# Next hop's rows split on GpSimd, and one pipeline of seven chunks between the two single sums

## The diff under test

Four things are edited.

1. In the ranking, the copy of the two side columns goes from DVE to ACT (`bring_sides`).
2. In `spmm`, POOL splits the next hop's rows instead of DVE, in two pieces after batches 4 and 5, and its three adds are spread over batches 1, 2 and 3. The split of the last group of a hop stays on DVE.
3. At the end of a hop ACT's queue issues the LATE store instead of SP's, and the first overflow gather of a hop stands behind batch 3 instead of batch 2.
4. All eight stages between the single sums become one stage, `between_sums`, with seven chunks of 14 blocks. PE treats two blocks at a time: one transpose gives 96 rows, and the weights are a 96 x 96 matrix with the 48 x 48 one twice on its diagonal. The work of PE is 14 jobs, `(0, c)` for the L2 product of chunk c and `(1, c)` for the L3 product. Each chunk of the result goes to the node table by itself, and POOL copies it to the accumulator. For the doubled matrices two more small loads and two memsets stand in the stage that loads the parameters.

```diff
-                    nc.vector.tensor_copy(weigh[u][:, :, P:KW], sides[:, bass.ds(g, 1), :, :].rearrange("p a k s -> p (a k) s")).then_inc(tiles_hot, 1)
...
-                    pe.wait_ge(tiles_hot, g * 2 + 2)
+                    pe.wait_ge(tiles_hot, g + 1)
+                    pe.wait_ge(sides_in, g + 1)
...
+                def bring_sides(g, u):
+                    nc.scalar.copy(weigh[u][:, :, P:KW], sides[:, bass.ds(g, 1), :, :].rearrange("p a k s -> p (a k) s")).then_inc(sides_in, 1)
...
-                keep_counts(0, 0)
-                keep_counts(1, 1)
+                bring_sides(0, 0)
+                bring_sides(1, 1)
+                for i in range(2):
+                    keep_counts(i, i)
+                    bring_sides(2 + i, i)
                 with act.Fori(0, NT4 - 1) as t:
                     for j in range(4):
                         keep_ranks(t * 4 + j, j % 2)
                         keep_counts(t * 4 + (j + 2), j % 2)
+                        bring_sides(t * 4 + (j + 4), j % 2)
...
                             fetch(h * NGRP + 1, 1, b)
-                            if h and b == 0:
-                                store(h, FIRST_TILE[LATE], NB, NGRP)
...
                             if enters and b == 3:
                                 move(h - 1, LATE, NGRP)
+                                act.wait_ge(ov_in, 16 * h * NGRP)
+                                act.sem_inc(move_seen, 1)
+                                act.dma_start(table_v[:, FIRST_TILE[LATE]:NB, :], accD[:, FIRST_TILE[LATE]:NB, :]).then_inc(x_stored, 16)
...
+                    def split_rest(g, d):
+                        cols = bass.ds(d * (QB4 * D), QB4 * D)
+                        pool.wait_ge(added_up, g * 3 + 6)
+                        pool.sem_inc(split_seen, 1)
+                        nc.gpsimd.tensor_tensor(next_rest[:, cols], accD_raw[:, cols], acc_top[:, cols], ALU.subtract).then_inc(next_resting, 1)
+
+                    def split_low(g, d):
+                        cols = bass.ds(d * (QB4 * D), QB4 * D)
+                        pool.wait_ge(next_resting, g + 1)
+                        pool.sem_inc(split_seen, 1)
+                        nc.gpsimd.tensor_tensor(next_low[:, cols], next_rest[:, cols], next_top[:, cols], ALU.subtract).then_inc(next_split, 1)
...
-                            if b == (2 if opens else 0):
+                            if b == (3 if opens else 0):
                                 gather_overflow(g, h if opens else 0)
-                            if not opens and b == 2:
-                                if h:
-                                    pool.wait_ge(x_moved, NBATCH * h)
-                                    pool.sem_inc(add_seen, 1)
-                                    pool.wait_ge(rest_moved, NBATCH * h)
-                                    pool.sem_inc(add_seen, 1)
-                                add_up(g - 1, d - 1, 0)
-                            if not opens and b == 3:
-                                add_up(g - 1, d - 1, 1)
-                                add_up(g - 1, d - 1, 2)
+                            if not opens and b == 1 and h:
+                                pool.wait_ge(x_moved, NBATCH * h)
+                                pool.sem_inc(add_seen, 1)
+                                pool.wait_ge(rest_moved, NBATCH * h)
+                                pool.sem_inc(add_seen, 1)
+                            if not opens and 1 <= b <= 3:
+                                add_up(g - 1, d - 1, b - 1)
+                            if not opens and h + 1 < hops and b == 4:
+                                split_rest(g - 1, d - 1)
+                            if not opens and h + 1 < hops and b == 5:
...
-                        if h + 1 < hops and (not isinstance(d, int) or d > 0):
-                            split_next(g - 1, d - 1)
...
-        steps(l2_mid)
-        node_linear(D, lambda b, n: tmp[:, bass.ds(b, n), :], L2_t, lambda b, n: f01[:, bass.ds(b, n), :])
...
-        node_linear(D, lambda b, n: xc[:, bass.ds(b, n), :], L3_s, lambda b, n: f01[:, bass.ds(b, n), :])
...
+        CB = 14
+        NCH = NB // CB
+        PAIRS = CB // 2
+        assert NB % CB == 0 and NCH > 4
+        JOBS = [(0, 0), (0, 1), (0, 2), (0, 3)]
+        for c in range(NCH):
+            JOBS.append((1, c))
+            if c + 4 < NCH:
+                JOBS.append((0, c + 4))
+        JOB_AT = {j: i for i, j in enumerate(JOBS)}
...
+                    def weigh_in(c):
+                        x_c = blocks(xc, c)
+                        done(nc.vector.tensor_tensor(blocks(accD, c), blocks(accD, c), wide_cols(c1, c), ALU.mult))
+                        link(nc.vector.tensor_tensor(blocks(tmp, c), x_c, wide_cols(no_edge, c), ALU.mult))
+                        nc.vector.tensor_tensor(blocks(tmp, c), blocks(tmp, c), blocks(accD, c), ALU.add).then_inc(given, 1)
+
+                    def centre(c):
+                        i = JOB_AT[0, c]
+                        dve.wait_ge(mapped, i + 1)
+                        for h, (lo, hi) in enumerate(halves):
+                            m = nc.vector.tensor_tensor(blocks(f01, c)[:, lo:hi, :], result(i, h), l2b_r[:, :].unsqueeze(1).broadcast_to([P, hi - lo, D]), ALU.add)
+                            m.then_inc(taken, 1)
+                        dve.wait_ge(taken, 2 * i + 2)
+                        link(nc.vector.scalar_tensor_tensor(blocks(f01, c), blocks(f01, c), 0.0, blocks(xc, c), ALU.max, ALU.add))
+                        link(nc.vector.tensor_reduce(node_cols(s1, c), blocks(f01, c), AX, ALU.add))
+                        link(nc.vector.tensor_scalar(node_cols(s1, c), node_cols(s1, c), 1.0 / D, None, ALU.mult))
+                        nc.vector.tensor_tensor(blocks(f01, c), blocks(f01, c), wide_cols(s1, c), ALU.subtract).then_inc(centred, 1)
+
+                    def spread(c):
+                        dve.wait_ge(squared, c + 1)
+                        link(nc.vector.tensor_reduce(node_cols(s2, c), blocks(tmp, c), AX, ALU.add))
+                        nc.vector.tensor_scalar(node_cols(s2, c), node_cols(s2, c), 1.0 / D, EPS, ALU.mult, ALU.add).then_inc(root_asked, 1)
+
+                    def scale(c):
+                        dve.wait_ge(root_done, c + 1)
+                        link(nc.vector.reciprocal(node_cols(s2, c), node_cols(s1, c)))
+                        nc.vector.tensor_tensor(blocks(xc, c), blocks(f01, c), wide_cols(s2, c), ALU.mult).then_inc(given, 1)
+
+                    def weigh_out(c):
+                        i = JOB_AT[1, c]
+                        dve.wait_ge(mapped, i + 1)
+                        for h, (lo, hi) in enumerate(halves):
+                            w = node_cols(c2, c)[:, lo:hi].unsqueeze(2).broadcast_to([P, hi - lo, D])
+                            nc.vector.tensor_tensor(blocks(f01, c)[:, lo:hi, :], result(i, h), w, ALU.mult).then_inc(taken, 1)
+
...
+                    weigh_in(0)
+                    weigh_in(1)
+                    for c in range(NCH + 3):
+                        if c + 2 < NCH:
+                            weigh_in(c + 2)
+                        if c < NCH:
+                            centre(c)
+                        if 1 <= c <= NCH:
+                            spread(c - 1)
+                        if 0 <= c - 3 < NCH:
+                            weigh_out(c - 3)
+                        if 1 <= c <= NCH:
+                            scale(c - 1)
...
+                    def keep(j):
+                        i = JOB_AT[j]
+                        act.wait_ge(turned, i + 1)
+                        if i >= 2:
+                            act.wait_ge(mapped, i - 1)
+                        nc.scalar.copy(turnedT[i % 2][:, 0:4 * P], banks[0:2 * D, 2 * (i % 2), 0:4 * P])
+                        nc.scalar.copy(turnedT[i % 2][:, 4 * P:PAIRS * P], banks[0:2 * D, 2 * (i % 2) + 1, 0:(PAIRS - 4) * P]).then_inc(kept, 1)
...
+                    keep((0, 0))
+                    keep((0, 1))
+                    keep((0, 2))
+                    square(0)
+                    for c in range(1, NCH + 1):
+                        if c + 2 < NCH:
+                            keep((0, c + 2))
+                        if c < NCH:
+                            square(c)
+                        root(c - 1)
+                        keep((1, c - 1))
...
+                    def turn(i):
+                        which, c = JOBS[i]
+                        at = (tmp, xc)[which]
+                        pe.wait_ge(given, i + 1)
+                        if i >= 2:
+                            pe.wait_ge(kept, i - 1)
+                        for k in range(PAIRS):
+                            b = c * CB + 2 * k
+                            m = nc.tensor.transpose(banks[0:2 * D, 2 * (i % 2) + k // 4, k % 4 * P:(k % 4 + 1) * P],
+                                                    at[:, b:b + 2, :].rearrange("p b f -> p (b f)"), ident[:, :])
```

(28 more changed lines are left out.)

177 lines of the change are left out of this document (77 added, 100 removed).

## The program it belongs to

```python
# L0: ten hops
def step(f, _):
    msg = f[src] * edge_weight[:, None]
    agg = segment_sum(msg, dst)
    return (1.0 - ALPHA) * agg + ALPHA * feat_0, None
# L1: an edge MLP, its messages summed at dst
# L2: one sum of neighbours, then a linear layer
agg = segment_sum(features[src] * ci[src][:, None], dst) * cj[:, None]
h = where(in_deg[:, None] > 0, agg, features)
out = relu(h @ W.T + b)
# L3: h = x @ W, one sum of neighbours, batch norm
h = x @ W
msg = h[src] * norm[:, None]
agg = segment_sum(msg, dst) + b
```

## Where the time went without the edit

| | |
|---|---|
| median of 3 runs | 9277.12 us (9276.87 to 9287.62) |
| the profiled execution, its own time | 9278.54 us |
| its span from first to last instruction | 9276.8 us |
| busy over the span | PE 84%, DVE 74%, ACT 44%, POOL 58% |
| mean granted clock of PE | 0.917 of 2.4 GHz |

### Its profile

How to read it: one execution, slowest core, us unless ns; L and a number is a source line. 1 busy time by engine, 2 the same in 40 slices (tenths; PEclk the granted TensorE clock), 3 DMA queues, 4 the chain that set the end, 5 groups by cost and what they waited for, 6 DMA issues and landing times. The chain is left out here.

```text
span 9276.8 us, 553347 instructions
## 1 busy us (share of the span) xinstructions
PE 7757.2 (84%) x229013; PEld 6502.3 (70%) x229013; DVE 6897.0 (74%) x13595; ACT 4054.9 (44%) x8996; POOL 5377.3 (58%) x5457
## 2 busy tenths in 40 slices
PE   4957757799999999999999999598999998598595
PEld 4956657788888888888888889344445444387494
DVE  6789878888888888888888888544444444586487
ACT  1249979733334333333333334244444444333142
POOL 2510000277777777777777777477777777375074
PEclk9999955699999999999999999799999999798597
DMA  5300055699999999999999999533323333196195
GB/s 83 97 24 0 0 182 223 241 302 304 304 302 304 301 300 301 301 302 303 303 300 302 304 302 317 157 78 77 78 77 79 80 77 77 41 312 214 60 323 165
DMA packets 573286, 1832.00 MB, mean 197 GB/s; under 512 B 215134, under 2 KB 276598, under 8 KB 571518
## 3 DMA queue, kind: packets, MB, share of 16 engines
q1 hardware_dynamic: 494078, 1777.39, 57.3%
q0 software_dynamic: 59776, 46.03, 4.2%
q10 hardware_dynamic: 19328, 7.36, 0.5%
HBM read 1667.65 MB, written 157.79 MB: 197 GB/s over the span
## 5 line engine op out<-in xcount | busy, mean ns | idle before, releaser
L1316 POOL TENSOR_TENSOR arena<-arena 128x768 bf16<-128x768 f32 (+2 forms) x1800 | 2746.0, 1526 | 1141.6 <-DVE arena L1386 1137.5
L1269 ACT CAST arena<-banks 128x384 bf16<-128x384 f32 (+1 forms) x3600 | 1745.6, 490 | 3002.9 <-DVE banks L1382 3000.2
L1418 PE MATMUL banks<-arena 128*128 128x48 bf16 x58800 | 2464.3, 183 | 4.3 <-issue 4.3
L1418 PEld LDWEIGHTS banks<-arena 128*128 128x128 fp8e4 x58800 | 2312.1, 95 | 47.1 <-issue 44.5
L1430 PE MATMUL banks<-arena 32*128 32x144 bf16 x118800 | 2203.3, 223 | 72.0 <-POOL arena L1316 52.4
L1418 PE MATMUL banks<-xc,arena 128*128 128x48 bf16 x24500 | 2029.5, 184 | 278.8 <-DVE arena L1386 231.6
L1418 PEld LDWEIGHTS banks<-xc,arena 128*128 128x128 fp8e4 x24500 | 1877.9, 95 | 410.6 <-issue 268.0
L1386 DVE TENSOR_TENSOR arena<-banks,arena 128x384 f32<-128x384 f32 (+1 forms) x3600 | 1925.0, 567 | 273.9 <-ACT arena L1269 129.8
L1382 DVE TENSOR_TENSOR banks<-banks,wslot 128x384 f32<-128x384 f32 (+1 forms) x3600 | 1872.9, 566 | 176.8 <-PE banks L1418 154.3
L1430 PEld LDWEIGHTS banks<-arena 32*128 32x128 bf16 x118800 | 1868.0, 93 | 166.5 <-POOL arena L1316 46.1
L1687 POOL DMA_INDIRECT f<-node_table,idx x1568 | 1564.4, 998 | 558.1 <-issue 467.8
(11 more groups left out here) (363 smaller groups left out, 10597.0 us busy)
## 6 DMA issues: line engine op xcount, KB each, us to landing
arena<-onehots SPq DMA_DIRECT2D x1200, 768.0 KB, 4.6
arena<-onehots SPq DMA_DIRECT2D x300, 864.0 KB, 4.8
arena<-onehots SPq DMA_DIRECT2D x300, 800.0 KB, 4.4
arena<-in_dst SPq DMA_DIRECT2D x195, 512.0 KB
onehots<-arena SPq DMA_DIRECT2D x100, 768.0 KB, 3.2
arena<-key_rows SPq DMA_DIRECT2D x196, 196.0 KB
f<-node_table,idx POOLq DMA_INDIRECT x1568
onehots<-arena SPq DMA_DIRECT2D x25, 864.0 KB, 3.5
```

The source lines that it names most:

```text
L1269: nc.scalar.copy(mp_high[:, b % 3, tiles, :], bank).then_inc(top_done, 1)
L1316: nc.gpsimd.tensor_tensor(mp_low[:, b % 3, 0:NTILE[b], :], mp_rest[:, b % 3, 0:NTILE[b], :], mp_mid[:, b % 3, 0:NTILE[b], :], ALU.subtract ...
L1418: m = nc.tensor.matmul(to, hot[:, i * P:(i + 1) * P], x_part, start=c == 0, stop=c == 2)
```

## Measured

Change in run time: -3.8%.

The changed kernel takes 8930.73 us (median of 4 runs, 8925.15 to 8931.59) against 9277.0 beside it (4 runs, 9273.92 to 9287.62): 0.9624, interval 0.9607 to 0.964. The profiled execution has a span of 8923.4 us against 9276.8. The forecast of 8954 is 23 us too high. That it came so near is in part luck: about 60 us gained that it doesn't have stand against 21 us lost in the ranking and 21 us that it counted on at the ends of the hops.

A forecast was written before the change was run, and what follows sets the result against it. PE was taken as nearly full in the hops, held each group by DVE's split, with no overlap between the single sums. 9278.5 - 149 - 25 - 151 + 2 = 8955.5, so 8954 us for a median; range 8905 to 9010.

The forecast's parts named there:

- The split in the hops, -149: Nine hops: without DVE's split on the path each group gains 0.72 us, 16.08 to 15.36; 149 us, bounds 0 and 228.
- The rival with POOL as the bound: Hops: POOL, 85% busy, becomes what PE waits for and half the gain goes; 9029 us, chance 0.11.
- the one on the slower side: Hops: POOL's two subtractions take 3 us each, groups 17.8 us, kernel slower than before at 9459 us; chance 0.02.
- excluded by hop ten: Hops: gaining 1.07 us per group, 228 us, if the 0.48 us idle also went; ruled out because hop ten kept it.
- The end of a hop, -25: Nine hop ends: reordered gather and late store on ACT gain 2.8 us each, 25 us; bounds 0 and 49.
- that chain: Hop end: store gates gather, row gates DVE's batch 5, next gather follows at 3033.2; mark about 1.4 us earlier.
- the 1.4 for the split that DVE drops: Hop end: DVE drops one 2.0 us split in the busiest group, of which 1.4 us per hop was counted.
- the rival with the DMA queue: Hops: rings refill later, groups after each end run at DMA's pace, 4 us lost per hop; 8990 us, chance 0.12.
- Between the single sums, -151: Stage between the single sums: new stage takes 97.5 us against 248.7 at 1.2 GHz; gain 151 us, bounds 131 and 166.
- The excluding pair: Between the single sums: POOL's copies and DVE's two-input SBUF instructions exclude each other; 10 us later if taken in full.
- The ranking, 0 with bounds -24 and +33: Ranking steps: ACT's wait for PE's counts hides the moved copy; 0 taken, bounds 24 us gained and 33 lost.
- The small terms: 1 us lost for two more loads and memsets, 1 us lost for the later first gather of a single sum.

## Afterwards

### Why the prediction was right, and where it was not

- **The split in the hops, -149: right in size, and the steps are shown.** At the old place of the PE loop the group went from 16.08 to 15.36, exactly the step forecast, with one wait for POOL in 3300 us. POOL's halves cost 0.51 us, not 0.60. The rival with POOL as the bound was not seen (POOL busy 828 of 1000 us, six waits of 1.9 us together), nor the one on the slower side.
- **"0.48 us that waited for nothing the profile shows, which I take for the loop's own branch", and a further gain "excluded by hop ten": this step failed.** The idle time is no constant of the loop. It was 0.22 us in all hops of the changed kernel, and the other 0.26 went, but for two hops, with the place of the loop in PE's instruction list. The trace of before could have said it: the single sums run the same loop at other places, and their marks were 15.09 us apart with 0.21 of idle time:

```profile
8257.19 0.18 PE L1418 MATMUL banks<-f,arena 128*128 128x48 bf16 x1 [0.21 <-issue]
8272.28 0.18 PE L1418 MATMUL banks<-f,arena 128*128 128x48 bf16 x1 [0.21 <-issue]
```

  It was worth about 60 us (61 by the medians, 57 in the hops), which the forecast doesn't have.
- **The end of a hop, -25: failed.** The waits moved as forecast and nothing was gained (8930.43 against 8930.73 with the end undone). I had written that the store still gates the gather and the row still gates batch 5, and should have let that chain decide: its 1.4 us, and the 1.4 for the split that DVE drops, did not appear. The ends gained 0.4 us each by the trace. Part of it may be the rival with the DMA queue: PE's waits for fetches were 17.1 us (6 waits) from 2000 to 5490 us before and are 34.9 (11 waits) now, though at the ends alone, 2 us per hop. They don't come from the edits at the end: up to 5200 us they are 31.3 us here and 31.9 with the end undone.
- **Between the single sums, -151: the build-up was right, the end 11 us too long** (8 to 9 by the other traces that have the whole change). Iterations 0 to 6 took 13.4, 8.5, 9.1, 9.8, 11.1, 7.0 and 7.2 us against 13.8, 9.0, 10.3, 12.4, 12.4, 7, 7; the drain 14.0 against 16.7; what follows 3.8 against 6. Iterations 3 and 4, where I let PE's chain at 1.2 GHz decide, and the drain make 6.6 of the 11. The clock can explain only part of it: it was 0.75 in iteration 3 (8362 to 8372 us), but 0.50 throughout iteration 4 and 0.50 in the drain up to 8405 us. So the chain itself was sized too long, and no run parts the two. The excluding pair did cost DVE: three instructions of `scale` of 1.33 instead of 0.86 us, 1.4 us in all, not 10, since the other four copies fell, nearly whole, into times in which DVE stood idle. A copy took 0.75 us, not 1.47. By the rule of the Trainium skill (SBUF — State Buffer, "Who interferes with whom") this is the pair that excludes each other, and the trace agrees for the three that met.
- **The ranking, 0 with bounds -24 and +33: it was +21** (22.4 less 1 for the loads). I asked what hides ACT's copy, and ACT's copy was indeed hidden. What I did not ask is what the instruction had done for others where it stood. Without it, DVE's `by_edge` starts sooner behind `by_tile` and catches POOL's subtraction, and PE waits for POOL 89 times for 0.29 us. By the same section of the Trainium skill a single-input DVE instruction in a two-port mode has the pair to itself, and whoever comes second waits for all of it; the subtraction's 0.45 us beside DVE's 0.48 agree; that this instruction is in such a mode is not shown otherwise.
- **The small terms** are too small to tell: 1 us for the loads fits (1769.7 against 1768.5 in the run that has them without the ranking's edit), and the first single sum grew by 1.0 us here and by up to 3.6 in other traces with the later gather.

So the errors were +21 (ranking), -61 (idle time at the branch), +21 (end of a hop: 25 forecast, 4 by the trace) and -11 (between). That makes -30; the profiled execution, 8925.15 us, is 30 below the 8955.5 of the sum, the median 23 below 8954. The total is nearer than its terms, since two errors of 21 went against one of 61: that is luck.

### What to carry to other kernels

When an instruction leaves a list, ask not only who did its work for nothing but whom it kept apart: what followed it now starts earlier, and may hold a partner that had slipped in before. When the same loop stands at several places of a program, compare its idle time at the branch at each of them before calling it a constant. And undo each edit of a bundle by itself: here one edit lost 21 us in its own stage and won about 60 in another, and two edits brought nothing that could be measured.

### What the runs showed of the hardware

- The idle time of PE at the branch of a loop of 690 products, each with its weight load, was 0.22 or 0.48 us with the same code. It was 0.48 to 0.52 at the loop's old place and with one or three more instructions ahead of it (15.36 to 15.41 us per group), but for two hops at 0.26, and 0.21 to 0.24 with six or nine more (15.10). The loop's two other copies in the single sums were at 0.21 to 0.22 in both kernels. What makes the difference stays open.
- The wait for DVE covered this time: with DVE's split on the path, the group stayed at 16.08 us at either place.
- A POOL subtraction on one column took 0.19 us or 0.45, by whether DVE's 0.48 us instruction had begun 0.02 us before it or 0.07 to 0.08. A spare DVE copy of 0.17 us paid for itself (21 us over 196 steps); a memset of 0.06 us did not.
